# VectorE's decay scans ahead of the collection of state products, in the second layer of a two-layer kernel on one core

### What is the reference?

```python
def _ssd(dt, A, xh, Bm, Cm):          # 4 heads of 64, state of 64
    dA = jnp.exp(dt * A)
    def step(S, inp):
        dA_t, dt_t, x_t, B_t, C_t = inp
        S = S * dA_t[:, :, None, None] + (dt_t[:, :, None] * x_t)[..., None] * B_t[:, None, None, :]
        y = jnp.einsum('bhpn,bn->bhp', S, C_t)
        return (S, y)
...
xBC = jax.nn.silu(_dconv(xBC, conv_w, conv_b))
...
y = _ssd(dt, A, xh, Bm, Cm) + Dp[None, None, :, None] * xh
y = y.reshape(Bsz, L, D_INNER) * jax.nn.silu(z)
y = y * jax.lax.rsqrt(jnp.mean(y * y, -1, keepdims=True) + EPS) * norm_w
return y @ out_w.T
...
out_fwd = _mamba2(x, f_...)
out_bwd = _mamba2(jnp.flip(x, 1), b_...)
return out_fwd + jnp.flip(out_bwd, 1)
```

### Which lines change?

In each step of the second layer VectorE does `scans(u + 1)`, the scans of the next unit's decays, before `outputs(u)`, the collection of the current unit's y and state products. Nothing else differs: the instructions, buffers, banks and the programs of the other engines are the same.

```diff
@@ -2109,9 +2109,9 @@
                     for u in range(NU):
                         if u + 1 < NU:
                             conv(u + 1)
-                        outputs(u)
                         if u + 1 < NU:
                             scans(u + 1)
+                        outputs(u)
                         for q in eh_at(u):
                             residual(q)
                         if u + 1 < NU:
```

### What did one profiled run look like?

The page is one execution under the profiler, slowest core; times in us unless marked ns, Lnnn a source line. Parts: engine busy times, 40 slices in busy tenths (PEclk is TensorE's granted clock), DMA queues, the critical chain, the costliest instruction groups (busy, mean ns, idle before and its releaser), DMA issues. The chain is left out here.

```text
span 710.2 us, 15783 instructions
## 1 busy us (share of the span) xinstructions
PE 628.8 (89%) x6016; PEld 509.5 (72%) x6016; DVE 446.9 (63%) x1169; ACT 323.3 (46%) x775; POOL 260.8 (37%) x273
## 2 busy tenths in 40 slices
PE   5997999999999999999999997388499999999844
PEld 2556996479998469998459886366387787777744
DVE  5279750763430564441497774588269999999853
ACT  3462235744444754443744421335268467463510
POOL 3001287301110001110354632238554456556583
PEclk9899899999999999999999999579799999999885
DMA  8300231116764016661010100330123021000021
GB/s 268 118 1 2 88 127 49 55 39 180 204 192 135 1 32 199 193 191 42 24 42 17 31 17 2 106 93 31 44 62 86 21 76 43 15 17 1 23 56 53
DMA packets 40602, 52.84 MB, mean 74 GB/s; under 512 B 5584, under 2 KB 30160, under 8 KB 40528
## 3 DMA queue, kind: packets, MB, share of 16 engines
q1 hardware_dynamic: 37456, 45.53, 21.3%
q0 software_dynamic: 3072, 6.30, 2.9%
HBM read 41.26 MB, written 10.55 MB: 73 GB/s over the span
## 5 line engine op out<-in xcount | busy, mean ns | idle before, releaser
L967 POOL TENSOR_TENSOR og_g<-o_g,gate 128x512 f32<-128x512 f32 x32 | 41.0, 1283 | 261.1 <-DVE o_g L1128 146.4
L834 ACT ACTIVATE hT<-bank,we 128x128 f32<-128x128 f32 x156 | 44.9, 385 | 77.5 <-PE bank L709 77.5
L600 PE MATMUL bank<-xT,wqkv 128*128 128x512 f32 x128 | 62.9, 615 | 0.0
L1233 DVE TENSOR_SCALAR ebuf<-ebuf 128x512 f32<-128x512 f32 x64 | 28.8, 450 | 54.1 <-ACT ebuf L894 54.0
L1143 DVE TENSOR_TENSOR obuf<-bank,we 128x128 f32<-128x128 f32 x39 | 11.2, 287 | 72.3 <-PE bank L719 72.3
L1097 DVE TENSOR_TENSOR sm<-bank,causal 128x512 f32<-128x512 f32 x64 | 41.1, 683 | 17.5 <-PE bank L618 17.5
L894 ACT ACTIVATE ebuf<-bank 128x512 f32<-128x512 f32 x64 | 38.0, 598 | 25.8 <-PE bank L600 22.2
L719 PE MATMUL bank<-we,hT 128*128 128x128 f32 x312 | 43.3, 282 | 0.0
L926 POOL DMA_INDIRECT xn<-eo_sorted,posi x32 | 31.6, 986 | 30.9 <-DMA eo_sorted<-obuf 21.9
L1776 POOL TENSOR_TENSOR xdt<-xtok,dt_all 128x512 f32<-128x512 f32 x16 | 16.7, 1043 | 67.7 <-ACT xtok L1675 67.6
L709 PE MATMUL bank<-xTr_all,we 128*128 128x128 f32 x312 | 41.2, 275 | 0.0
(11 more groups left out here) (283 smaller groups left out, 1554.3 us busy)
## 6 DMA issues: line engine op xcount, KB each, us to landing
we<-in_we SPq DMA_DIRECT2D x39, 578.0 KB, 4.0
w<-in_we SPq DMA_DIRECT2D x19, 258.0 KB, 3.1
xs_sorted<-zero_t SPq DMA_DIRECT2D x1, 2496.0 KB, 12.5
eo_sorted<-obuf SPq DMA_DIRECT2D x39, 64.0 KB, 3.8
xTr_all<-xs_sorted SPq DMA_DIRECT2D x9, 256.0 KB, 3.6
wqkv<-in_w_qkv SPq DMA_DIRECT2D x2, 768.0 KB, 8.2
x_all<-in_x SPq DMA_DIRECT2D x4, 256.0 KB, 3.8
xr<-xs_sorted SPq DMA_DIRECT2D x4, 256.0 KB, 2.9
```

The costliest lines, as they stand in the source:

```text
L600: filled0(pe.matmul(o[:, :], wqkv[:, c:c + P], xT[:, g, :], start=True, stop=True), "qk", g, j)
L834: m = act.activation(hT[:, t % 2, i, :], psum0("eh", t)[:, i * P:(i + 1) * P], ACT.Gelu, bias=bias[:, i:i + 1])
L967: pool.tensor_tensor(og_g[:, :, :], o_g[:, :, :], gate[:, :, p * P:(p + 1) * P], ALU.mult).then_inc(og_ready, 1)
```

### How fast was the old version?

| what | value |
|---|---|
| median of 3 runs | 709.67 us (707.07 to 710.25) |
| the profiled execution's own time | 711.96 us |
| its span | 710.2 us |
| granted TensorE clock, mean | 0.942 of full speed |
| PE busy | 628.8 us (89%) |
| DVE busy | 446.9 us (63%) |
| ACT busy | 323.3 us (46%) |
| POOL busy | 260.8 us (37%) |

### Faster or slower?

New time over old: 1.0415, so slower.

The kernel with the change takes 739.79 us (median of 4 runs, 737.65 to 740.08), against 709.81 us before (median of 4 runs): 1.0415 times the time, 95% interval 1.0388 to 1.0442, or 30.0 us more. The profiled execution took 740.08 us, with a span of 738.4 us and a mean granted TensorE clock of 0.928 (0.942 before).

What follows compares the result with a forecast made beforehand. The prediction took the second layer's steps to be bound by TensorE's program order and bank rotation. Steps 3 to 12 add 17 us, steps 0 and 13 about 1 us each: +19 us, 728.7 us, range 720 to 735 us.

Steps and rivals of the forecast that it cites:

- 1.7 us a step: Second layer, steps 3 to 12: 2.32 us of scans before the collection delay TensorE by 1.7 us each, 17 us together.
- the odd step that the prediction worked out: From the first decay transposes' end to the products' end: 3.14 us before, 4.8 us in the new order, +1.7 us.
- The 1 us that step 0 was to pass on: Second layer, step 0: the delay goes on through GpSimd's scatters, about 1 us.
- What the prediction gave to steps 12 and 13: Step 12 pays +1.7 us like the other steps from 3 on; step 13 passes on about 1 us.
- The argument that the gain is small: Earlier scans end the expert matmuls' 0.63 us wait in even steps; at best five such waits are won, giving 707 us.

### Why the prediction had the bank waits and left out the clock

The steps named here are those of the second layer's loop, counted from 0; each finishes one unit and prepares the next.

- The prediction said that TensorE, which works in program order and takes the eight PSUM banks in rotation, would wait for the banks that VectorE's collection frees. That is the main cause, and it is shown: in steps 3 to 11 its waits for y and the state rose from 0.2 to 19.8 us. With VectorE's scans in front as in the change, but with the next unit's transposes and products on other banks, the kernel took 708.8 us, 0.9993 (0.9966 to 1.0020) of the kernel before. With those same banks and the collection in front it took 716.6 us. So the changed order has no cost of its own that shows beside the one through the banks.
- It forecast 728.7 us at most likely and 735 us at most; the time was 739.8 us. The step that failed is that it put the lower clock behind the new waits at nothing: it charged 1.7 us a step, times ten, and let TensorE's matmuls take as long as in the kernel before, where TensorE was granted 1.00 (2.4 GHz) all through steps 3 to 11. In the changed kernel it was granted 0.93 there: behind its waits the clock fell to 0.50 (1.2 GHz) for some microseconds in five of the nine steps, and 32 expert matmuls took 5.47 us instead of 3.84.
- The size of this missing term is measured. With repeats of cheap transposes in TensorE's waits, the clock stayed at 1.00 in steps 3 to 11 and the changed kernel took 727.8 us, 1.0246 (1.0222 to 1.0270) of the kernel before. Without the repeats it took 737.4 us on the same chip, 1.0392 (1.0358 to 1.0426), and 739.8 us in the first runs, 1.0415 (1.0388 to 1.0442). So some 18 of the 30 us are the bank waits, and about 10 us are the lower clock behind them (9.6 us on the same chip, 12 us against the first runs). In steps 3 to 11 alone it is 15.5 and 8.8 us; the two traces without repeats give nearly the same split, with 15.7 us more idle time of TensorE and 8.5 us more busy time for the same matmuls.
- The trace of the kernel before already had a case of it. In its step 13 TensorE waited 2.21 us for VectorE's convolution, and its clock was then 0.50 from 660 to 666 us; four transposes took 1.12 us, and 0.65 us in other steps, and 16 matmuls of the output product took 3.09 us, and 2.05 us in the steps beside it:

```profile
659.78 1.12 PE L1451 MATMUL bank<-ident,dAz_all 128*128 128x128 f32 x4 [2.21 <-DVE cv L1980]
...
663.80 3.09 PE L1558 MATMUL bank<-outw,yT_all 128*128 128x128 f32 x16
```

- The forecast of 1.7 us a step was right on average at the full clock (15.5 us in nine steps), but the steps lie between 1.2 and 2.7 us, so that the agreement is in part luck. Step 3 cost 2.7 us: before, TensorE had been busy there for all of its 12.1 us. In the odd step that the prediction worked out, it let VectorE's scans begin when the first decay transposes end, at 577.43 us. VectorE was then still in its convolution, until 578.28 us, as this row of the kernel before shows, and the expert matmuls moved by 2.1 us; in the even step they moved by 1.4 us.

```profile
575.85 2.43 DVE L1980 SCALAR_TENSOR_TENSOR cv<-bank,convw,cv 128x256 f32<-128x256 f32 x6
```

- The 1 us that step 0 was to pass on was not there: the first sorted rows reached TensorE 39.7 us behind the first scan in both kernels. Step 3 began 1.1 us sooner behind the first scan than before, as TensorE's clock rose earlier in step 2 and its 32 expert matmuls took 3.84 us there instead of 4.57. What the prediction gave to steps 12 and 13, 2.7 us, is also the difference of the traces behind step 11, but by luck: step 12 took 4.3 us more, step 13 0.1 less, step 14 2.4 more, and the rest of the kernel 3.9 less.
- The argument that the gain is small was right: GpSimd's and the experts' waits for the scans did vanish (5.1 and 3.0 us in all before), and that was small beside what came in.
- The Trainium skill ("TensorE: Matmul & The Clock Gate", section "A second HAM failure mode: psum-queue depth-cycling") says of a kernel that cycles through PSUM banks that frequent short idle times between groups of matmuls made its clock go back and forth. By that rule, a change that puts a new wait into each step of a TensorE-bound stage has a second cost behind the waits. The traces here agree, with 8.8 us of it in steps 3 to 11 (145.8 less 137.0 us); the kernel before takes the banks in rotation too and kept 1.00 in these steps, with waits of at most 0.6 us.

### What carries over to other kernels?

Where TensorE takes PSUM banks in rotation, the order of the readers is part of the order of the writers: before moving a reader back, look up which job takes its bank next, and whether another assignment of banks, which adds no instruction, frees it from the wait. Such an assignment fits one order of the readers: here the new one took 708.8 us with the scans in front and 716.6 us with the collection in front.

When a forecast puts idle time into a stage in which TensorE now runs with hardly a gap at the full clock, the matmul times of the old trace no longer hold. Add a term for the lower clock, and take the length of its matmuls from stretches at 0.50 in the same trace.

To split waits from clock, fill the wait with repeats that write the same bank ahead of its signal, and only where the trace shows the wait. Compare such runs stage by stage, since the clock can also fall in a step that was not touched.

### What did the runs show of the hardware?

In steps 3 to 11 of the changed kernel the granted clock fell to 0.50 in five steps without any wait of TensorE longer than 2.5 us; some three to seven microseconds later it was back at 1.00. With the new banks and the collection in front it fell in step 7, where the longest wait was 0.98 us.

It did not fall after each wait: steps 3, 4, 6 and 9 of the changed kernel have waits of 2.1 to 2.5 us and kept 1.00. In two traces of the changed kernel it fell in the same five of the nine steps. But in step 0, where five traces have the same instructions and the same wait of 1.50 us, it kept 1.00 in three (the change alone twice, and the repeats in steps 3 to 12) and fell in two, and the step took 11.0 and 11.1 us instead of 9.4 to 9.5. Six executions of the changed kernel on one chip had mean clocks from 0.926 to 0.941 and times from 740.4 to 734.0 us, the longer the time, the lower the clock. What decides which wait is followed by a fall stays open.
